# Attention rebuilt: batches outside, head pairs inside, resident weight halves, values projected by row

**Profile.** One profiled execution on the slowest core, in us unless ns is written; L12 is line 12 of the kernel. 1 busy time (PEld: TensorE's weight loads), 2 busy tenths in 40 slices (PEclk: granted clock), 3 DMA queues, 4 the chain that ended last, 5 costly groups with the idle time before them and its releaser, 6 DMA issues. The chain is left out here.

```text
span 1718.4 us, 27654 instructions
## 1 busy us (share of the span) xinstructions
PE 1440.7 (84%) x8835; PEld 1115.1 (65%) x8835; DVE 936.7 (55%) x1986; ACT 818.3 (48%) x2090; POOL 654.5 (38%) x801
## 2 busy tenths in 40 slices
PE   5899999999996239999999905999999999995786
PEld 4666666666665238899999804666666666664454
DVE  6666666666666200111001136777777777777776
ACT  3666666666663102222222203566656566564753
POOL 1454544554543330011111072444444453443442
PEclk9999999999997569999999956999999999997897
DMA  8100000000002115455555230000000000002000
GB/s 242 51 13 1 12 12 0 12 12 12 0 2 105 43 67 185 156 182 190 190 187 174 103 98 25 1 14 10 3 12 12 0 12 12 0 1 56 1 25 25
DMA packets 66513, 97.11 MB, mean 57 GB/s; under 512 B 28333, under 2 KB 57930, under 8 KB 60458
## 3 DMA queue, kind: packets, MB, share of 16 engines
q1 hardware_dynamic: 56218, 52.20, 10.2%
q0 software_dynamic: 8112, 41.91, 7.1%
q10 hardware_dynamic: 2112, 2.10, 0.3%
HBM read 83.86 MB, written 19.45 MB: 60 GB/s over the span
## 5 line engine op out<-in xcount | busy, mean ns | idle before, releaser
L650 POOL TENSOR_TENSOR att_probs<-att_probs,att_rsum 128x384 f32<-128x384 f32 x320 | 215.4, 698 | 505.9 <-DVE att_rsum L846 505.9
L725 ACT ACTIVATE att_probs<-att_s,att_negmax 128x256 f32<-128x256 f32 (+3 forms) x512 | 264.1, 526 | 27.1 <-DVE att_negmax L841 25.2
L985 PE MATMUL att_ring<-ident,att_probs 128*128 128x128 f32 x1280 | 199.4, 284 | 56.2 <-DVE att_probs L854 33.9
L1324 ACT ACTIVATE ex_a<-ex_h,g_small 128x256 f32<-128x256 f32 x184 | 87.1, 473 | 324.1 <-PE ex_h L1395 324.1
L985 PEld LDWEIGHTS att_ring<-ident,att_probs 128*128 128x128 f32 x1280 | 135.3, 141 | 131.0 <-issue 55.4
L841 DVE TENSOR_REDUCE att_negmax<-att_s 128x2 f32<-128x768 f32 (+3 forms) x256 | 211.1, 824 | 8.8
L1343 DVE TENSOR_SCALAR ex_t<-ex_t,g_small 128x256 f32<-128x256 f32 x46 | 22.9, 539 | 350.7 <-DMA g_small<-small_rows,g_owner 204.0
L1395 PE MATMUL ex_h<-ex_t,g_w 128*128 128x256 f32 x736 | 209.6, 408 | 1.1 <-DVE ex_t L1343 1.1
L1395 PEld LDWEIGHTS ex_h<-ex_t,g_w 128*128 128x128 f32 x736 | 190.6, 331 | 6.5 <-DVE ex_t L1343 1.5
L1408 PE MATMUL ex_y<-g_w,ex_a 128*128 128x256 f32 x736 | 188.7, 379 | 0.0
L1003 PE MATMUL att_z<-att_pT,att_v 128*64 128x256 f32 (+1 forms) x1536 | 166.9, 352 | 1.5 <-DVE att_pT L866 1.5
(11 more groups left out here) (277 smaller groups left out, 2800.4 us busy)
## 6 DMA issues: line engine op xcount, KB each, us to landing
g_w<-in_L_ffn_fc_w SPq DMA_DIRECT2D x16, 1024.0 KB, 5.3
ex_rows<-sent_rows SPq DMA_DIRECT2D x23, 256.0 KB, 2.9
made_rows<-ex_y SPq DMA_DIRECT2D x23, 256.0 KB, 2.1
x_sb<-in_x SPq DMA_DIRECT2D x4, 512.0 KB, 8.6
in_c<-in_ctx ACTq DMA_DIRECT2D x4, 512.0 KB, 9.2
out<-x_sb SPq DMA_DIRECT2D x4, 512.0 KB, 2.9
sent_rows<-in_x SPq DMA_DIRECT2D x1, 1792.0 KB, 23.6
g_small<-small_rows SPq DMA_DIRECT2D x8, 134.0 KB, 5.3
```

What stands on the lines that cost most here:

```text
L650: pool.tensor_tensor(tile, tile, rsum[:, j, h:h + 1].to_broadcast([P, width[j]]), ALU.mult) \
L725: act.activation(probs[:, j, h, 0:width[j]], s_ps[i % 2][:, h, 0:width[j]], ACT.Exp, bias=negmax[:, j, h:h + 1], accum_out=sums[:, j, h:h ...
L985: last = pe.transpose(bank_of("T", q)[:, P * n:P * n + P], probs[:, j, h, P * t:P * t + P], m.ident[:, :])
```

**Starting point.**

- time, median of 3 runs (lowest to highest): 1721.43 us (1717.08 to 1723.88)
- the profiled execution's own time: 1720.04 us
- its span in the trace: 1718.4 us
- PE busy, share: 1440.7 us, 84%
- VectorE (DVE) busy: 936.7 us, 55%
- ScalarE (ACT) busy: 818.3 us, 48%
- GpSimd (POOL) busy: 654.5 us, 38%

**Computes.**

```python
def _L0_xattn_ref(query_input, key_input, value_input, W_Q, W_K, W_V, W_O, b_Q, b_K, b_V, b_O):
    q = jnp.einsum('bpd,hde->bphe', query_input, W_Q) + b_Q
    k = jnp.einsum('bpd,hde->bphe', key_input, W_K) + b_K
    v = jnp.einsum('bpd,hde->bphe', value_input, W_V) + b_V
    attn_scores = jnp.einsum('bqhe,bkhe->bhqk', q, k) / ATTN_SCALE
    attn_scores = jnp.where(causal_mask, attn_scores, IGNORE)
    pattern = jax.nn.softmax(attn_scores, axis=-1)
    z = jnp.einsum('bkhe,bhqk->bqhe', v, pattern)
    out = jnp.einsum('bphe,hed->bpd', z, W_O) + b_O
    return out
...
x = x + _L0_xattn_ref(_layernorm(x), ctx_1024, ctx_1024, ...)   # 16 heads of 64, causal
x = x + _L0_ffn_ref(_layernorm(x), ...)                          # top 2 of 8 experts
x = x + _L1_xattn_ref(_layernorm(x), ctx_1024, ctx_1024, ...)   # the same, no biases, |q - k| <= 128
x = x + _L1_ffn_ref(_layernorm(x), ...)                          # adapters
```

**Modification.** Batches are now the outer order and the eight head pairs the inner, written out without a hardware loop. All weights of an attention are loaded once, in halves of eight units, and their high and low parts stay in SBUF; three units are split by ScalarE and VectorE ahead of the first item, five by GpSimd in the first items. Values are projected with tokens on the partitions, for eight heads and one token tile at a time, one such unit per item, so the turn of the values (VR) and one of the two copies are gone. The stage ahead of each attention is gone: the first batch is prepared at its start, each next one inside the items of the batch before it, with the reciprocal root on GpSimd. Mask and maximum become one VectorE instruction per head. VectorE adds the output into x straight from PSUM; the ScalarE copy and the GpSimd add are gone, and so the bank is given back by VectorE.

```diff
...
     dve_norms = (0, TPB - 1) if narrow_first else (0,)
     pool_norms = [i for i in range(TPB) if i not in dve_norms]
-    order = [("S", 0), ("Q", 0), ("S", 1), ("K", 0), ("PVB", 0)] + [("T", q) for q in t_of[0]] + \
-            [("S", 2), ("S", 3)] + [("T", q) for q in t_of[1]] + \
-            [("VT", 0), ("O", 0), ("O", 1), ("VR", 0), ("PVA", 0)] + [("T", q) for q in t_of[2] + t_of[3]]
-    ring_jobs = [o for o in order if o[0] in ("Q", "K", "VT", "VR", "T", "O")]
+
+    slots = [(g, t) for g in range(2) for t in range(TPB) if any(t in [x[0] for x in seen[j]] for j in (2 * g, 2 * g + 1))]
+
+    Q, K, V, O = "Q", "K", "V", "O"
+    units = [(K, 0), (Q, 0), (V, 0), (V, 1), (O, 0), (Q, 1), (K, 1), (O, 1)]
...
+    def queue():
+        jobs = []
+        if first:
+            jobs += [("CT", 0, 0), ("CT", 0, 1)]
+        jobs += [("K", 0), ("UT", 0, 0), ("UT", 0, 1), ("Q", 0)] + [("V", u) for u in range(TPB)]
+        for n in range(N):
+            b, p = divmod(n, NP)
+            if n + 1 < N:
+                jobs += [("Q", n + 1), ("K", n + 1)]
+            jobs += [("T", n, q) for q in t_of[0] + t_of[1]]
+            if TPB + n < N:
+                jobs.append(("V", TPB + n))
+            if first and b + 1 < B and p in CT_AT:
+                jobs.append(("CT", b + 1, CT_AT.index(p)))
+            if b + 1 < B and p in UT_AT:
+                jobs.append(("UT", b + 1, UT_AT.index(p)))
+            if n >= 1:
+                jobs += [("O", n - 1, 0), ("O", n - 1, 1)]
+            jobs += [("T", n, q) for q in t_of[2] + t_of[3]]
+        return jobs + [("O", N - 1, 0), ("O", N - 1, 1)]
+
+    ring_jobs = queue()
+    turn_number = {job: k for k, job in enumerate(ring_jobs)}
...
-        o_sb = sb("o_sb", [P, 2, BANK], F32)
...
-                with sp.Fori(1, NP) as p:
-
-                    sp.wait_ge(w_ready, p * 3)
-                    sp.wait_ge(wo_ready, p * 1)
-                    if biased:
-                        sp.wait_ge(bvz_ready, p * 1)
...
+                def load_unit(i):
+                    kind, half = units[i]
+                    if i >= STAGES:
+                        wait_unit(sp, *units[i - STAGES])
+                    if kind == O:
+                        sp.dma_start(stage[:, i % STAGES, :].rearrange("p (n d) -> p n d", d=D), wo_dram(half)) \
+                            .then_inc(unit_loaded[i], 16)
+                        return
+                    for k in range(KD):
+                        dst = stage[:, i % STAGES, SIDE * k:SIDE * k + SIDE]
+                        src = w_dram[which[kind]](half, k)
+                        if len(src.shape) == 3:
+                            dst = dst.rearrange("p (n e) -> p n e", e=DH)
+                        sp.dma_start(dst, src).then_inc(unit_loaded[i], 16)
...
+                def split_unit(i):
+
+                    pool.wait_ge(unit_loaded[i], 16 * (1 if units[i][0] == O else KD))
+                    raw = stage[:, i % STAGES, :]
+                    done = sum(3 if units[e][0] == Q else 2 for e in range(EARLY, i)) - (i - EARLY)
+                    if units[i][0] == Q:
+                        pool.tensor_tensor(raw, raw, scale.to_broadcast([P, KD * SIDE]), ALU.mult).then_inc(unit_step, 1)
+                        pool.wait_ge(unit_step, done + 1)
+                        done += 1
+                    hi, lo = unit_halves(i)
+                    raw = unit_raw(i)
+                    over = one.to_broadcast([P, KD * SIDE]) if units[i][0] == O else \
+                        one.rearrange("p (k n) -> p k n", k=1).to_broadcast([P, KD, SIDE])
+                    pool.tensor_tensor(hi, raw, over, ALU.mult).then_inc(unit_step, 1)
+                    pool.wait_ge(unit_step, done + 1)
+                    pool.tensor_tensor(lo, raw, as_f32(hi), ALU.subtract).then_inc(unit_pool, 1)
+
...
-                def x_of(a, p, b):
-
-                    pool.wait_ge(o_read, per_item(p, b, 2, a - 1))
-
-                    ge(pool, x_added, per_item(p, b, 2, a - 3))
-                    t0 = TPB * ((b - 1) % B) + 2 * a
-                    rows = m.x[:, t0:t0 + 2, :].rearrange("p t d -> p (t d)")
-                    pool.tensor_tensor(rows, rows, o_sb[:, a, :], ALU.add).then_inc(x_added, 1)
-
...
+                def root_of(b):
+
+                    pool.wait_ge(var_ready, b + 1)
+                    pool.tensor_tensor(col["r0"][:, :], col["veps"][:, :], m.consts[:, 2:3].to_broadcast([P, TPB]), ALU.pow) \
+                        .then_inc(root_ready, 1)
+
...
-                def vt_of(p, b):
-                    act.wait_ge(vt_done, per_item(p, b, 1, 2))
-                    act.activation(vT[:, :], bank_of("VT", 0)[:, :], ACT.Copy).then_inc(vT_ready, 1)
-
-                def vr_of(p, b):
-                    act.wait_ge(vr_done, per_item(p, b, 1, 2))
-                    act.activation(v[:, (b + 1) % 2, :, :, :],
-                                   bank_of("VR", 0)[:, :].rearrange("p (t h e) -> p t h e", t=TPB, h=2),
-                                   ACT.Copy).then_inc(v_ready, 1)
-
...
+                def v_of(unit):
+                    act.wait_ge(v_done, unit + 1)
+                    b, half, t = unit // NP, unit % NP // TPB, unit % TPB
+
+                    ge(act, pvb_done, NP * (b - 1) + TPB * half + TPB)
+                    act.activation(v[:, t, SIDE * half:SIDE * half + SIDE], bank_of("V", unit)[:, :], ACT.Copy).then_inc(v_ready, 1)
+
...
-                def o_of(a, p, b):
-
-                    act.wait_ge(o_done, per_item(p, b, 2, a - 1))
-
-                    ge(act, x_added, per_item(p, b, 2, a - 3))
-                    act.activation(o_sb[:, a, :], bank_of("O", a)[:, :], ACT.Copy).then_inc(o_read, 1)
-
...
+                def u_of(b, g):
+
+                    ge(dve, ut_done, 2 * b + g)
+                    for i in range(2):
+                        t = 2 * g + i
+                        dve.tensor_scalar(u[:, i, :], m.x[:, TPB * b + t, :], m.mv[:, TPB * b + t, 0:1], col["rstd"][:, t:t + 1],
+                                          ALU.subtract, ALU.mult).then_inc(u_ready, 1)
+
...
-                def max_of(i, p, b):
...
                     j = place[i]
-                    dve.wait_ge(s_done, per_item(p, b, TPB, i + 1))
-                    edges = [n for n, (_, kind) in enumerate(seen[j]) if kind is not None]
-                    kinds = [seen[j][n][1] for n in edges]
-                    tiles = s_ps[i % 2][:, :, 0:width[j]].rearrange("p h (t n) -> p h t n", n=P)
-                    tiles = tiles[:, :, edges[0]:edges[-1] + 1:max(1, edges[-1] - edges[0]), :]
-                    mask = m.masks[:, kinds[0]:kinds[-1] + 1, :].rearrange("p (a k) n -> p a k n", a=1) \
-                        .to_broadcast([P, 2, len(kinds), P])
-                    dve.tensor_tensor(tiles, tiles, mask, ALU.add).then_inc(masked, 1)
-                    dve.wait_ge(masked, per_item(p, b, TPB, i + 1))
-                    dve.tensor_reduce(negmax[:, j, :], s_ps[i % 2][:, :, 0:width[j]], AX.X, ALU.max,
-                                      negate=True).then_inc(max_ready, 1)
-
-                def rsum_of(i, p, b):
-                    dve.wait_ge(exp_ready, per_item(p, b, 2 * TPB, 2 * i + 2))
+                    dve.wait_ge(s_done, TPB * n + i + 1)
+                    for h in range(2):
+                        tile = s_ps[i % 2][:, h, 0:width[j]]
+                        dve.tensor_tensor_reduce(tile, tile, mask[:, mask_at[j]:mask_at[j] + width[j]], -1.0, 3.0e38, ALU.add,
+                                                 ALU.min, accum_out=negmax[:, j, h:h + 1]).then_inc(max_ready, 1)
+
...
+                def add_out(n, a):
+
+                    b = n // NP
+                    dve.wait_ge(o_done, 2 * n + a + 1)
+                    ge(dve, x_added, 2 * (n - 1) + a + 1)
+                    if biased and n % NP == 0:
+                        dve.wait_ge(bo_added, TPB * b + TPB)
+                    rows_ = m.x[:, TPB * b + 2 * a:TPB * b + 2 * a + 2, :].rearrange("p t d -> p (t d)")
+                    dve.tensor_tensor(rows_, rows_, bank_of("O", n, a)[:, :], ALU.add).then_inc(x_added, 1)
+
+                def after_batch(b):
+
+                    dve.wait_ge(x_added, 2 * NP * (b + 1))
+                    statistics_of(b)
...
+                        add_out(n - 1, 0)
+                        add_out(n - 1, 1)
+                    for q in t_of[2] + t_of[3]:
+                        turn_of(n, q)
+                    if p == 0 and b >= 1:
+                        after_batch(b - 1)
+                    if b + 1 < B:
+                        if p == UT_AT[0] - 3:
+                            if first:
+                                dve.wait_ge(rows.x_loaded[b + 1], 16)
+                                statistics_of(b + 1)
+                            variance_of(b + 1)
+                        elif p in (UT_AT[0] - 1, UT_AT[1] - 1):
+                            if p == UT_AT[0] - 1:
```

(250 more changed lines are left out.)

744 lines of the change are left out of this document (305 added, 439 removed).

**Estimate beforehand.** TensorE was taken to bound both attentions. Turns 45, constant waits 18 and start 10, less 15 us for moved preparation, made some 60 us won: 1660 us, with 1615 to 1705 holding it 8 times in 10.

**After the run.** Slower: a run takes 0.68% more time than it did.

The changed kernel takes 1733.36 us (median of 4 runs, 1732.53 to 1733.6) where the kernel before takes 1721.46: a ratio of 1.0068, 95% interval 1.0048 to 1.0089. It is slower, where 1660 us and a gain were predicted.

What follows compares the result with a forecast made beforehand.

Steps and rivals of the forecast that it cites:

- TensorE sets the pace of both attentions: Both attentions: TensorE busy 225 of 240 us in the first, 334 of 360 in the second, so it bounds them.
- four turns per item: Value turns leaving TensorE: 1.1 us per item as recorded, counted as 0.7 for overlap, 45 us over 64 items.
- constant waits: Gaps put down to issue ahead of the first scores, 19.4 us in 26 items: 15 to 20 us back, both attentions.
- the start: Shorter start: 10 us won, with no profile row for it.
- the preparation that moves into the items: 72 turns of context and input move from the start into the items, about 0.2 us each: 15 us lost.
- so only what leaves TensorE, or the gaps ahead of its work, shows in the time: Both attentions: with TensorE as bound, savings on ScalarE, GpSimd or VectorE were counted as off the path.
- The way to slower that was named: Fused instruction costs twice its estimate on VectorE, or adds return output banks late: 16.5 us items, 1780 us; slower given 0.09.

**Why the prediction was wrong.**

The prediction said 1660 us: TensorE sets the pace of both attentions, four turns per item leave it (45 us), constant waits give 18 us, the start 10 us, and the preparation that moves into the items costs 15 us. (An item is one head pair in one batch, 32 per attention; a plain one does nothing for the next batch.) Measured were 1733.36 us, 11.9 us slower than before.

- **The main cause was not in the sum at all.** The change loads the second batch's context behind the copies of the experts' tables in one queue. TensorE waits 30.20 us for it in the third item, which takes 48.3 us where its like take 15.6. With those copies issued behind the context loads, and nothing else changed, the kernel took 1700.93 us, 32.4 us less, and was faster than before (ratio 0.9893, interval 0.987 to 0.9915). The step that failed was "so only what leaves TensorE, or the gaps ahead of its work, shows in the time": it priced the moved preparation by its TensorE work alone, and never asked when its data would arrive. Before, all of the context was asked for at the start, from ScalarE's queue, and behind the same copies stood only weights that were first used at 76 us, so that no engine waited; moving three context loads behind the copies put them on the path. Of the load's lateness 12.7 us is the issuing of the copies and at least 17 us their data.
- **The second omission was the weights.** They were loaded and split pair by pair before; now all eight units are split in the start and the first items, five of them by GpSimd at 4.3 to 6.2 us a unit, in front of its divisions. With those five given to ScalarE and VectorE besides, the kernel took 1684.44 us, 16.5 us less again (12.1 us between the two profiled executions), and the first four items of the second attention 58.4 instead of 68.7 us.
- **That TensorE sets the pace was right, the size was not.** Putting four turns back ahead of every value projection, in the kernel with the copies moved, added 23.6 us, 0.25 to 0.43 us in a plain item, where 0.7 was counted. The recorded 272 ns of each overlap their neighbours by more than was allowed: the four that were put back span 0.60 us in the trace, so one starts about 0.11 us after the other ((0.60 - 0.27) / 3), and by estimate the four take 0.44 us of TensorE's time, which is what a plain item of the first attention grew by. Nearly half of the 23.6 us (11.3 us in the profiled execution) came from the first five items of the second attention, at a granted clock of 0.77 in some stretches.
- **The plain items came out nearly as forecast, partly by luck.** They fell from 15.28 and 15.45 us (the means of the two attentions) to 14.5 and 14.6. Over the 31 steps from the first item to the last of each that is 952.7 - 31 x 29.1 = 51 us, where turns and constant waits were to give 63. Half of the 0.8 us in the first attention and a third in the second is the turns; the rest (which may be the loop, fewer ScalarE copies, GpSimd's adds gone or VectorE's faster divisions) was not taken apart. The 18 us for constant waits were read from a row of weight loads, which overlap the matmuls: the loads stood idle for 19.4 us, but the matmuls of the same products for 0.5 us, so that row does not carry the term.
- **The moved preparation was priced nearly right.** It was 15 us, as TensorE work. In the kernel with the copies moved and GpSimd's splits gone, the 31 steps take 471.0 and 457.7 us where 31 plain items would take 449.5 and 452.6, 27 us more. About 18 of them are the preparation at the rate of the later batches; the rest falls in the items of the first batches, and the third and fifth item of the first attention alone take 18.9 and 18.4 us where their like later take 15.9 and 15.6, for a reason that was not isolated. In the first attention an item with half a batch of context or input to turn in it takes 15.6 us whether four turns more are in it or not, so there TensorE isn't what sets it; what does was not isolated.
- **The start** gave 6.4 us in the first attention (first scores at 34.64 instead of 41.05 us) where 10 were counted. In the second it gave nothing: from the last expert's product to the first scores it takes 77 us in both. The weights are loaded 54 us after that product in either kernel, and from there to the first scores it takes 23 us in either.
- **The way to slower that was named did not decide it.** It was that the fused mask and maximum costs twice its estimate, or the adds from PSUM return the output banks late. The fused instruction takes 510 to 516 ns on average for 320 elements, where the estimate comes to 493; it was the same with the copies moved alone, when the kernel was 21.5 us faster than before. TensorE did wait for the adds, ten times and 10.1 us in all, and as much (10.2 us) in that faster kernel, so they are not what made the change slower.

So with the two omissions removed the kernel takes 1684.44 us, 37 us below the kernel before where 60 were forecast; the turns, at most 23.6 of 45 us, leave the largest gap. The stall (32.4) and the splits (16.5) then turn 37 us won into 12 lost (37.0 - 32.4 - 16.5 = -11.9).

On the queue: the load behind the copies landed 23.0 us after its issue, with no copies 3.9 to 5.8 us; from ScalarE's queue, 5.9 us ahead of the large copies, it took 10.5 us. The Trainium skill says on its page "DMA: Bandwidth & Descriptors", section "Queues, rings and completion order", that a DMA engine consumes one ring's descriptors in ring order and takes turns between the queue rows that have work. The 23.0 us agree with the first; the 10.5 us are no clean test of the second, since that load did not start behind the large copies.

**What to carry to other kernels.**

When work moves from a stage of its own into a pipeline, follow each of its inputs back to its issue: what stands ahead of it in that queue, when is it issued, and when is it first wanted. Large copies that nobody needs soon go behind every load that the next items wait for, and one-time work such as splitting weights goes to an engine that no early item waits on. When every engine's busy time falls while the span grows, as here, time has gone into waits; the lengths of consecutive items show where, before any instruction is doubted.

**What the runs showed of the hardware.**

- VectorE's division of a 128x256 tile, SBUF to SBUF, took 596 ns on average in the kernel before, 417 after the change and 362 over the first items without GpSimd's splits. The groups by shape, before:

```profile
L854 DVE TENSOR_SCALAR att_probs<-att_probs,att_rsum 128x256 f32<-128x256 f32 x128 | 71.1, 596 | 2.3
```

  and after:

```profile
L877 DVE TENSOR_SCALAR att_probs<-att_probs,att_rsum 128x256 f32<-128x256 f32 x128 | 48.1, 417 | 2.4
```

  The instruction is the same; GpSimd was busy for 654.5 us before and 452.1 after. That its work beside a division lengthens it shows in the changed kernel's timeline: two pairs of divisions on VectorE,

```profile
1117.45 2.30 DVE L877 TENSOR_SCALAR att_probs<-att_probs,att_rsum 128x256 f32<-128x256 f32 x2
...
1135.24 2.31 DVE L877 TENSOR_SCALAR att_probs<-att_probs,att_rsum 128x256 f32<-128x256 f32 x2
```

  and GpSimd's splits in the same time:

```profile
1117.67 1.94 POOL L630 TENSOR_TENSOR att_stage<-att_stage,consts 128x1024 f32<-128x1024 f32 x1
...
1135.46 1.94 POOL L637 TENSOR_TENSOR att_w_hi<-att_stage,consts 128x1024 fp32r<-128x1024 f32 x1
```

  Both times the pair ends 0.14 to 0.15 us after the split beside it, and takes 2.3 us where a pair elsewhere in these items takes 0.61. The Trainium skill says on its page "SBUF — State Buffer", section "Who interferes with whom", that an instruction of this kind on VectorE and one on GpSimd can shut each other out of a shared pair of ports for a whole instruction; these times agree with it.
- The fused instruction writes its minimum out by a second instruction of 140 ns, which overlaps its successor: at 80.14 us of the changed kernel both start together.
- A wait of 30.20 us also cost clock: the granted clock was 0.50 of full, the lower level, from 85 to 115 us, so the first products after the wait ran at 1.2 GHz.
